# A five-stage transformer tower on eight cores: attention values in halves, strided roundings, a norm moved ahead of a block change, transposes in the last steps, paired hidden tiles

## The chip, the cores and the metric

The kernel runs on one Trainium2 chip, on all 8 of its cores. Each core computes one sequence of 512 tokens of 256 numbers by itself. The time is the device time of the slowest core: before the change 596.34 us, the median of 3 runs (595.28 to 597.41).

## The reference

```python
h = attention(x)                     # 16 heads of 16, softmax, out-projection, bias
n = layernorm(h)
h = h + delta_block(n)               # r = rms_norm(n): q, k, v, gate = r @ Wq, Wk, Wv, Wg (256 -> 8 x 128)
                                     # gated delta rule over 512 tokens, state 128 x 128 per head; @ Wo; relu^2 MLP
h = h + experts(layernorm(h))        # 8 experts of 352 hidden, top 2, softmax router, one shared expert
h = h + ssm_convolution(layernorm(h))    # K[h, l] = 2 Re sum_n Cw exp(dtA l), by rfft / irfft
p = layernorm(h) @ U1                # 256 -> 64
h = h + gelu(p @ V1 + b1) @ U2 @ V2 + b2     # 64 -> 1024 -> 64 -> 256
```

x is (8, 1, 512, 256) in f32. The filter K of the convolution depends on weights alone and is called "the taps" below.

## The kernel before, in words

The program is five blocks, one after another: `attention_stage`, `delta_stage`, the experts, `convolution_stage` and `low_rank_stage`. Inside a block every engine has a program of its own, written out by hand in the order in which it runs, and engines wait for each other on semaphores. At the end of a block all engines meet: none starts the next block before the last one, the sync engine's queue (SP) included, has finished this one.

**Attention.** Scores are made twice. `unit(u)` on TensorE makes a score tile with queries on the rows (`scores`, two products at `L780`), from which VectorE takes the row maximum (`L727`, one reduction per unit); there are 32 units, `FIRST` = 10 of them ahead of the steps, then `UNITS_IN[n]` in step n: 2, 2, 2, 4, six times 2, and none in the last six of the 16 steps. The maxima go by transposes (`L791`) and by a DMA into one more row of the stacked queries (`shifted[g]`); `SHIFT_IN` puts this into steps 3, 6 and 10. A step n handles four heads and 128 keys: `scoresT_of(n, 0)` and `scoresT_of(n, 1)` make a pair of transposed score tiles each (`scoresT`, two banks, `L805`), ScalarE makes the exponential of each (`L656`) into `probs`, and `values(n - 1)` multiplies the previous step's four exponentials by the values (`heads`, `L814`): four products of 32 output rows, each head on its own quarter of the rows.

**The taps** are computed under the attention, by `TapTables`. Angles of 2048 numbers per partition go through four fractions: VectorE rounds them (`L319`, "rounding"; `ROUNDS_BEFORE` = (4, 4, 10, 14) says ahead of which unit's reduction), POOL subtracts the rounded part (`L356`). ScalarE makes the sines in step `SINES_BEFORE` = 3 (`L245`) and the sizes' exponentials before the steps of `SIZES_BEFORE` = (0, 6, 6) (`L270`). POOL multiplies the tables. Then TensorE makes eight rounds of products (`L412`), each gathered into the `taps` tile: even rounds by VectorE, odd ones by ScalarE (`L436`), and SP stores it in eight DMAs (`L445`). The normalised values of head quads 0 and 1 (`HOPS` = 2) go through POOL (`L617`), after a round trip of their sums through DRAM on SP's queue.

**The start of the delta stage.** TensorE warms with 16 identity transposes (`WARM`, `L2010`). VectorE computes the norm of `resid` (`layer_norm`), POOL its root, TensorE transposes the rows (`L2014`), ScalarE rounds them to `RT_hi` and copies them to `RT`, VectorE makes `RT_lo` (`L1736`). `cut_weights(n)` on ScalarE rounds a weight matrix to its high part, `cut_rest` on VectorE makes the low part (`L1160`), and `project(n, t)` multiplies them in three passes (`L1829`). SP loads five small weights, waits until the taps are stored, loads Wv and Wg; Wk and Wq were loaded during the attention.

**The experts.** The last of four row tiles is normalised at the end of the delta stage (`residual_norm.vector(dve, 1, resid)`); the experts' block transposes all four, copies to `XT_hi` (`L2234`) and `XT`, and begins the products (`L2422`). Expert weights are cut on POOL (`ExpertWeights.cut`) one expert ahead.

**The last stage.** `up(f)` makes the hidden tile f (`L2741`), ScalarE its GELU, and one product with `u2` (`L2752`, 64 output rows) sums it into `rb`; `QT` and its row of ones times `v2` give the output (`L2759`).

## Time and profile before

| | us |
|---|---|
| time of the profiled execution | 601.51 |
| its span on the slowest core, core 1 | 599.7 |
| spans of cores 0 to 7 | 585.7, 599.7, 584.9, 590.1, 584.5, 597.4, 588.2, 596.3 |
| median of the runs | 596.34 |
| busy on core 1: PE / DVE / ACT / POOL | 495.4 (83%) / 323.6 (54%) / 268.5 (45%) / 188.7 (31%) |

The span is the time from the first to the last instruction of a core; 601.51 is the device time of the same execution. PE is TensorE's products and PEld its loads of weights, DVE is VectorE, ACT ScalarE, POOL GpSimd, SPq the queue on which the sync engine issues DMAs. PEclk is the granted clock of TensorE as a share of 2.4 GHz. In a row of the timeline, "[1.99 <-PE scoresT L805]" says that the engine had been idle for 1.99 us and that this line of PE released it.

### The profile page before, as it was taken

Reading aid. Unit: us, or ns where it says so; the run is one execution under the profiler, and the core shown is the slowest. Engines: PE = TensorE matmul, PEld = TensorE weight load, DVE = VectorE, ACT = ScalarE, POOL = GpSimd, SP = SyncE. Lnnn points to the kernel's source line nnn. Section 1 sums busy time; section 2 is a strip of 40 time slices with the busy share of each in tenths; the row PEclk is TensorE's granted clock in tenths of the full one; section 3 lists DMA queues with packets and bytes.
Section 4 is the critical chain, followed back from the end, with each engine's and each line's share of the span. In section 5 each row is a group of like instructions: output and inputs, shape, how many; then the busy total and the mean of one; then the engine's idle time right before and its main releaser. Section 6 shows DMA issues by size and latency. Waiting matters only on the chain. (4 is left out here: it accounts for less than half of the span.)

```text
span 599.7 us, 7698 instructions; the slowest of 8 cores (584.5 to 599.7 us)
## 1 busy us (share of the span) xinstructions
PE 495.4 (83%) x2818; PEld 364.2 (61%) x2818; DVE 323.6 (54%) x757; ACT 268.5 (45%) x470; POOL 188.7 (31%) x120
## 2 busy tenths in 40 slices
PE   7636577889479896868989799876899999998977
PEld 5312122226456674756968788754688888897832
DVE  0897424334366599877778544736544544532520
ACT  1434866452247886474435224145344554420032
POOL 3495999900024111010010101629354412001400
PEclk9955556558768999797999899978889999999979
DMA  4687000100240202710200102044294040000001
GB/s 120 179 207 219 0 2 3 37 0 1 36 168 0 46 9 56 251 20 2 60 4 1 19 1 96 1 134 151 61 323 156 29 89 3 1 2 2 0 0 35
DMA packets 38647, 37.84 MB, mean 63 GB/s; under 512 B 22671, under 2 KB 29370, under 8 KB 38610
## 3 DMA queue, kind: packets, MB, share of 16 engines
q1 hardware_dynamic: 38242, 36.77, 21.2%
q10 hardware_dynamic: 368, 0.59, 0.3%
q8 instruction: 22, 0.36, 0.2%
q14 instruction: 15, 0.12, 0.1%
HBM read 31.65 MB, written 5.28 MB: 62 GB/s over the span
## 5 line engine op out<-in xcount | busy, mean ns | idle before, releaser
L727 DVE TENSOR_REDUCE maxima<-scores 128x2 f32<-128x1024 f32 x32 | 37.3, 1215 | 34.7 <-PE scores L780 34.7
L805 PE MATMUL scoresT<-qstack,kstack 49*128 49x512 f32 x64 | 32.9, 772 | 24.0 <-ACT probs L656 17.9
L656 ACT ACTIVATE probs<-scoresT 128x512 f32<-128x512 f32 x64 | 34.7, 595 | 34.5 <-PE scoresT L805 34.5
L805 PEld LDWEIGHTS scoresT<-qstack,kstack 49*128 49x128 f32 x64 | 13.6, 278 | 57.2 <-ACT probs L656 27.3
L1233 POOL TENSOR_TENSOR ro<-osum,minus_half 128x8 f32<-128x8 f32 x4 | 6.5, 1636 | 130.4 <-DVE osum L1685 130.4
L2354 DVE SCALAR_TENSOR_TENSOR pre<-m_ups,b,up 128x512 f32<-128x512 f32 (+1 forms) x27 | 20.1, 745 | 50.0 <-ACT up L2265 49.8
L2265 ACT ACTIVATE up<-m_ups,b 128x512 f32<-128x512 f32 (+1 forms) x27 | 18.5, 686 | 53.9 <-PE m_ups L2428 53.9
L2422 PE MATMUL m_ups<-m_XT_hi,vg_hi 128*128 128x512 f32 (+1 forms) x60 | 26.9, 449 | 8.4 <-DVE pre L2354 7.5
L780 PE MATMUL scores<-kstack,qstack 48*128 48x512 f32 x64 | 19.6, 655 | 13.5 <-DVE maxima L727 7.4
L814 PE MATMUL heads<-probs,vones 128*32 128x512 f32 x128 | 30.7, 1025 | 0.0
L1264 ACT ACTIVATE qkvg<-g_front 128x512 f32<-128x512 f32 x32 | 18.5, 597 | 25.3 <-PE g_front L1829 25.2
L1621 DVE TENSOR_TENSOR ytmp<-yrow,mblk 128x60 f32<-128x60 f32 (+24 forms) x124 | 26.2, 212 | 5.8 <-DMA mblk<-g_blocks 1.1
L1622 DVE TENSOR_TENSOR yrow<-yrow,ytmp 128x60 f32<-128x60 f32 (+24 forms) x124 | 26.2, 211 | 4.3
L2422 PE MATMUL m_ups<-m_XT_hi,vg_lo 128*128 128x512 f32 (+1 forms) x60 | 25.9, 432 | 0.0
L2211 POOL TENSOR_TENSOR m_rest_lo<-w,m_rest_hi 128x512 fp32r<-128x512 f32 (+1 forms) x12 | 11.9, 1009 | 43.6 <-ACT m_rest_hi L2259 43.6
L2341 DVE TENSOR_TENSOR m_hT_lo<-pre,m_hT_hi 128x512 fp32r<-128x512 f32 (+1 forms) x27 | 20.4, 756 | 9.1 <-ACT pre L2251 9.1
L1229 POOL TENSOR_TENSOR rk<-norm,minus_half 128x8 f32<-128x8 f32 x4 | 6.6, 1640 | 55.0 <-DVE norm L1574 55.0
L780 PEld LDWEIGHTS scores<-kstack,qstack 48*128 48x128 f32 x64 | 9.6, 297 | 21.4 <-DVE maxima L727 13.3
L2406 PE MATMUL m_outs<-m_rest_hi,m_hT_hi 128*128 128x256 f32 (+1 forms) x72 | 20.7, 288 | 0.0
L2406 PE MATMUL m_outs<-m_rest_hi,m_hT_lo 128*128 128x256 f32 (+1 forms) x72 | 20.6, 286 | 0.0
L2406 PE MATMUL m_outs<-m_rest_lo,m_hT_hi 128*128 128x256 f32 (+1 forms) x72 | 20.4, 284 | 0.0
L2422 PEld LDWEIGHTS m_ups<-m_XT_hi,vg_hi 128*128 128x128 f32 (+1 forms) x60 | 12.2, 204 | 13.3 <-DVE pre L2354 7.5
(380 smaller groups left out, 1365.4 us busy)
## 6 DMA issues: line engine op xcount, KB each, us to landing
qkvg<-in_w SPq DMA_DIRECT2D x9, 704.0 KB, 7.4
w<-in_w2a SPq DMA_DIRECT2D x9, 256.0 KB
staged<-qk_hi SPq DMA_DIRECT2D x8, 256.0 KB, 5.3
mblk<-g_blocks SPq DMA_DIRECT2D x16, 128.0 KB, 2.8
room<-in_fwd SPq DMA_DIRECT2D x1, 2048.0 KB, 10.8
inv<-in_inv SPq DMA_DIRECT2D x1, 2048.0 KB, 15.7
staged<-qk_lo SPq DMA_DIRECT2D x4, 256.0 KB, 5.6
room<-in_Wk SPq DMA_DIRECT2D x1, 1024.0 KB, 7.5
```

What stands on the lines that cost most here:

```text
L656: act.activation(probs[:, n % RING, i, :], scoresT[:, i % 2, :], ACT.Exp, scale=0.25)\
L727: dve.tensor_reduce(maxima[:, t, 2 * p:2 * p + 2], scores[:, 2 * (u % 2):2 * (u % 2) + 2, :], AXX, ALU.max).then_inc(score_free, 1)
L780: mm = pe.matmul(scores[:, 2 * (u % 2) + j, :], qstack[rows, p, t * P:(t + 1) * P], kstack[rows, p, :], start=True, stop=True)
L805: pe.matmul(scoresT[:, i % 2, :], kstack[rows, p, t * P:(t + 1) * P], qstack[rows, p, :], start=True, stop=True).then_inc(scoreT_full, 1)
L814: mm = pe.matmul(heads[32 * i:32 * i + 32, g % 2, :], vones[:, t, 4 * g + i, :], probs[:, n % RING, i, :], start=(t == 0), stop=(t == NJ - 1))
L1264: act.activation(heads(to, f), split(front[:, f, :]), ACT.Silu).then_inc(fb[f].free, 1)
L1621: inv(dve, dve.tensor_tensor(ytmp[:, 0:r, 0:n], known, coupling, ALU.mult))
L1622: inv(dve, dve.tensor_tensor(yrow[:, 0:r, j + 1:], yrow[:, 0:r, j + 1:], ytmp[:, 0:r, 0:n], ALU.subtract))
L2341: dve.tensor_tensor(hT_lo[0:s, e % 2, m, :], pre[0:s, k, :], hT_hi[0:s, e % 2, m, :].bitcast(F32), ALU.subtract).then_inc(hid_done, 1)
L2354: dve.scalar_tensor_tensor(out=pre[0:s, k, :], in0=ups[0:s, k, 1, :], scalar=b13[0:s, e, 1, m:m + 1], in1=up[0:s, k, :], op0=ALU.add, op1= ...
L2406: mm = pe.matmul(outs[:, k, j // 2, (j % 2) * D:(j % 2 + 1) * D], a[0:rows, k, m, j * P:(j + 1) * P], b[0:rows, m, :], start=(m == 0 and i ...
L2422: pe.matmul(ups[0:s, k, i, :], a[e % weights.RING][:, i, c, cols], XT_hi[:, c, :], start=(c == 0 and a is weights.hi), stop=False)
```

## The change

**1. The taps' roundings.** All four roundings read and write transposed views of their tiles, thus with a stride; the second runs four units later, the fourth two units earlier. The sizes' exponentials go to steps 7 and 8. SP fetches the second half of the stacked heads behind the wait for the first shift, and waits for the second shift ahead of the next loads.

```diff
-        dve.tensor_scalar(self.whole[k % 2], self.angles[n], self.MAGIC, -self.MAGIC, ALU.add, ALU.add)\
-           .then_inc(self.round_done, 1)
+        dve.tensor_scalar(self.whole[k % 2].rearrange("p b c -> p c b"), self.angles[n].rearrange("p b c -> p c b"),
...
-    SINES_BEFORE, SIZES_BEFORE = 3, (0, 6, 6)
...
+            sp.wait_ge(shifted[0], 2 * 16)
             fetch(sp, 1, 0)
-            sp.wait_ge(shifted[0], 2 * 16)
+            sp.wait_ge(shifted[1], 2 * 16)
...
-            ROUNDS_BEFORE = (4, 4, 10, 14)
+            ROUNDS_BEFORE = (4, 8, 10, 12)
```

**2. The steps.** `values` takes a half: 256 of the 512 columns, so that a step has eight products in the place of four, and a half stands behind each pair of transposed scores. In a step with units one stands between the halves. In the last six steps `fill` issues three identity transposes into the free `scores` tile. `heads_full` and `probs_free` are signalled by the second half.

```diff
-            def values(n):
+            def values(n, half):
                 g, t = n // NJ, n % NJ
+                cols = slice(half * S // 2, (half + 1) * S // 2)
                 if t == 0:
                     pe.wait_ge(max_done, g + 1)
                 for i in range(4):
                     pe.wait_ge(scoreT_free, 4 * n + i + 1)
-                    mm = pe.matmul(heads[32 * i:32 * i + 32, g % 2, :], vones[:, t, 4 * g + i, :],
-                                   probs[:, n % RING, i, :], start=(t == 0), stop=(t == NJ - 1))
-                mm.then_inc(heads_full if t == NJ - 1 else probs_free, 1)
+                    mm = pe.matmul(heads[32 * i:32 * i + 32, g % 2, cols], vones[:, t, 4 * g + i, :],
+                                   probs[:, n % RING, i, cols], start=(t == 0 and half == 0), stop=(t == NJ - 1),
+                                   skip_group_check=True)
+                if half == 1:
+                    mm.then_inc(heads_full if t == NJ - 1 else probs_free, 1)
...
+            def fill(count):
+                for _ in range(count):
+                    pe.transpose(scores[:, 0, 0:P], ident[:, :], ident[:, :])
...
             for n in range(STEPS):
+                some = list(range(at, at + UNITS_IN[n]))
+                at += UNITS_IN[n]
                 scoresT_of(n, 0)
                 if n > 0:
-                    values(n - 1)
+                    values(n - 1, 0)
                 if n == SINES_BEFORE:
-                    for u in range(at, at + UNITS_IN[n]):
-                        unit(u)
+                    values(n - 1, 1)
+                    while some:
+                        unit(some.pop(0))
+                if some:
+                    unit(some.pop(0))
+                elif FILLED:
+                    pe.wait_ge(score_free, at)
+                    fill(FILLED)
                 if n in SHIFT_IN:
                     maxima_of(SHIFT_IN[n])
                 scoresT_of(n, 1)
-                if n != SINES_BEFORE:
-                    for u in range(at, at + UNITS_IN[n]):
-                        unit(u)
-                at += UNITS_IN[n]
-            values(STEPS - 1)
+                if n > 0 and n != SINES_BEFORE:
+                    values(n - 1, 1)
+                while some:
+                    unit(some.pop(0))
+            for half in range(2):
+                values(STEPS - 1, half)
```

On TensorE, in attention steps 9 to 12 (`scores` is the unit's tile, `scoresT` the transposed pair, `heads<-probs,vones` the values), the order was:

```order
L780 MATMUL scores<-kstack,qstack 128x512 x4
L805 MATMUL scoresT<-qstack,kstack 128x512 x2
L814 MATMUL heads<-probs,vones 32x512 x4
L791 MATMUL heads<-ident,maxima 4x128 x4
L805 MATMUL scoresT<-qstack,kstack 128x512 x4
L814 MATMUL heads<-probs,vones 32x512 x4
L805 MATMUL scoresT<-qstack,kstack 128x512 x4
```

and is now, in the same place:

```order
L849 MATMUL scores<-kstack,qstack 128x512 x2
L874 MATMUL scoresT<-qstack,kstack 128x512 x2
L884 MATMUL heads<-probs,vones 32x256 x4
L910 MATMUL scores<-ident 128x128 x3
L860 MATMUL heads<-ident,maxima 4x128 x4
L874 MATMUL scoresT<-qstack,kstack 128x512 x2
L884 MATMUL heads<-probs,vones 32x256 x4
L874 MATMUL scoresT<-qstack,kstack 128x512 x2
L884 MATMUL heads<-probs,vones 32x256 x4
L910 MATMUL scores<-ident 128x128 x3
```

The second pair of a step stood right behind the first pair and the whole values product; now half a values product and the transposes stand between the pairs, and each pair has half a product behind it.

**3. The next norm in the attention's block.** `FirstNorm` is the delta stage's `layer_norm`, taken over word for word, with its root on POOL; VectorE runs it right behind `resid`. All gathers from round 1 on are ScalarE's. The eight stores go to `StoredTaps` and into the delta stage.

```diff
     def store(self, sp, taps):
-        sp.wait_ge(self.gathered_v, self.ROUNDS // 2)
-        sp.wait_ge(self.gathered_s, self.ROUNDS // 2)
...
         for j in range(4):
             for i in range(2):
-                sp.dma_start(to[j, :, :, i, :], self.taps[LA * j:LA * (j + 1), :, i, :]).then_inc(self.stored, 16)
...
+    def wait(self, eng):
+        eng.wait_ge(self.stored, 8 * 16)
...
+    def vector(self, dve, resid):
...
+        for j in range(NT):
+            ins = dve.bn_stats(stats[:, j, :], resid[:, j, :])
...
+        dve.tensor_scalar(var[:, 1, :], diff[:, :], 1.0 + RMS_EPS, RMS_EPS * LN_EPS, ALU.mult, ALU.add)\
+           .then_inc(self.asked, 1)
+        dve.wait_ge(self.rooted, 1)
+        for j in range(NT):
+            dve.tensor_scalar(self.rows[:, j, :], resid[:, j, :], mean[:, j:j + 1], rs[:, 1, j:j + 1],
...
+    def pool_root(self, pool, minus_half):
+        pool.wait_ge(self.asked, 1)
...
-            tables.store(sp, taps)
...
+            first_norm.pool_root(pool, minus_half)
...
-            for n in range(1, tables.ROUNDS, 2):
+            for n in range(1, tables.ROUNDS):
                 tables.scalar_gather(act, n, round_banks(n))
...
-            for n in range(2, tables.ROUNDS, 2):
-                tables.vector_gather(dve, n, round_banks(n))
+            dve.wait_ge(out_done, 2)
+            first_norm.vector(dve, resid)
```

On SP's queue, from the attention's end on (`taps` are the stores, `room<-in_Wv` and `RU<-in_Wg` the projections' weights), the order was:

```order
L445 DMA taps<-room 512x1x32 x8
L464 UNCONDITIONAL_BRANCH
L1163 UNCONDITIONAL_BRANCH
L1166 DMA wab<-in_wab 128x2x16
L1167 DMA dtb<-in_dtb 128x8
L1168 DMA alog<-in_alog 128x8
L1169 DMA upto<-in_upto 128x128
L1170 DMA beyond<-in_beyond 128x128
L1171 DMA ones<-in_ones 128x128
L1172 DMA past<-in_past 128x128
L886 DMA room<-in_Wv 128x2x1024
L886 DMA RU<-in_Wg 128x2x1024
```

and is now:

```order
L532 UNCONDITIONAL_BRANCH
L1240 UNCONDITIONAL_BRANCH
L1243 DMA wab<-in_wab 128x2x16
L1244 DMA dtb<-in_dtb 128x8
L1245 DMA alog<-in_alog 128x8
L1246 DMA upto<-in_upto 128x128
L1247 DMA beyond<-in_beyond 128x128
L1248 DMA ones<-in_ones 128x128
L1249 DMA past<-in_past 128x128
L464 DMA taps<-room 512x1x32 x8
L971 DMA RU<-in_Wg 128x2x1024
L971 DMA room<-in_Wv 128x2x1024
```

The branches are the change of block. The stores moved from ahead of it to behind the seven small loads, and Wg and Wv changed places.

**4. The start of the delta stage.** The rows are transposed ahead of the warming; VectorE copies `RT`, ScalarE only rounds `RT_hi`; Wk is cut in two halves, and the first half of a projection waits for the first half alone.

```diff
+        def cuts(n):
+            return [slice(f * BANK, (f + 1) * BANK) for f in range(2)] if n == K_ else [slice(0, GD)]
+
...
+            for k, cols in enumerate(cuts(n)):
+                eng.wait_ge(hi_done, turn + k)
+                eng.tensor_tensor(wq_lo[n][:, :, cols], wq_whole(n)[:, :, cols], wq_hi[n][:, :, cols].bitcast(F32),
...
-            sp.wait_ge(taps_stored, 8 * 16)
+            stored_taps.store(sp, taps)
+            projections.load(sp, w, G_)
+            stored_taps.wait(sp)
+            for c in range(ND):
+                fb[c].wait_full(sp, ("RT", c))
             projections.load(sp, w, V_)
-            projections.load(sp, w, G_)
...
+            fb[0].wait_full(act, ("RT", 0))
+            act.activation(RT_hi[:, 0, :], front[:, 0, :], ACT.Copy).then_inc(rt_read, 1)
+            act.wait_ge(rt_copied, 1)
+            act.activation(RT_hi[:, 1, :], front[:, 1, :], ACT.Copy).then_inc(fb[1].free, 1)
             cut_weights(K_)
-            for c in range(ND):
-                fb[c].wait_full(act, ("RT", c))
-                act.activation(RT_hi[:, c, :], front[:, c, :], ACT.Copy)
-                act.activation(RT[:, c, :], front[:, c, :], ACT.Copy).then_inc(fb[c].free, 1)
...
-            layer_norm()
-            cut_rest(dve, K_, 1)
+            for c in (1, 0):
+                if c == 1:
+                    fb[c].wait_full(dve, ("RT", c))
+                else:
+                    dve.wait_ge(rt_read, 1)
+                ins = dve.tensor_copy(RT[:, c, :], front[:, c, :])
+                ins.then_inc(rt_copied if c == 1 else fb[c].free, 1)
             for c in range(ND):
                 fb[c].wait_emptied(dve, ("RT", c))
                 dve.tensor_tensor(RT_lo[:, c, :], RT[:, c, :], RT_hi[:, c, :].bitcast(F32), ALU.subtract)\
                    .then_inc(rt_cut, 1)
+            cut_rest(dve, K_, 1)
...
             def project(n, t, parts=(0, 1)):
-                pe.wait_ge(wq_cut[n], 1)
                 for f in parts:
+                    pe.wait_ge(wq_cut[n], f + 1 if n == K_ else 1)
...
+            for c in range(ND):
+                for j in range(NT):
+                    pe.wait_ge(first_norm.rows_done, j + 1)
+                    mm = pe.transpose(front[:, c, j * P:(j + 1) * P], Rn[:, j, c * P:(c + 1) * P], ident[:, :])
...
             for i in range(WARM):
                 pe.transpose(tri[:, 3, 0:P], ident[:, :], ident[:, :])
-            for c in range(ND):
-                for j in range(NT):
-                    pe.wait_ge(rn_done, j + 1)
-                    mm = pe.transpose(front[:, c, j * P:(j + 1) * P], Rn[:, j, c * P:(c + 1) * P], ident[:, :])
```

TensorE's order there was (`g_front` holds the transposed rows and the projections, `g_tri` takes the warming):

```order
L464 UNCONDITIONAL_BRANCH
L1814 UNCONDITIONAL_BRANCH
L2010 MATMUL g_tri<-ident 128x128 x16
L2014 MATMUL g_front<-ident,O 128x128 x8
L1829 MATMUL g_front<-kq_hi,RT_hi 128x512 x2
L1829 MATMUL g_front<-kq_lo,RT_hi 128x512 x2
```

and is now:

```order
L532 UNCONDITIONAL_BRANCH
L1876 UNCONDITIONAL_BRANCH
L2074 MATMUL g_front<-ident,room 128x128 x8
L2077 MATMUL g_tri<-ident 128x128 x16
L1891 MATMUL g_front<-kq_hi,RT_hi 128x512 x2
L1891 MATMUL g_front<-kq_lo,RT_hi 128x512 x2
```

The eight transposes of rows and the 16 of the identity changed places.

**5. The experts.** POOL makes the low part of a cut in four pieces. The last row tile is normalised in the experts' block. TensorE transposes the first three tiles, then ten times the identity, then the last tile; ScalarE copies in the same parts. `compare` is split in two (`ties`), the choice starts one tile later, and a function table is loaded ahead of its use.

```diff
-        pool.tensor_tensor(self.lo[e % self.RING], self.whole[e % 2], self.hi[e % self.RING].bitcast(F32),
-                           ALU.subtract).then_inc(self.cut_done, 1)
+        for i in range(2):
+            for c in range(ND):
+                ins = pool.tensor_tensor(self.lo[e % self.RING][:, i, c, :], self.whole[e % 2][:, i, c, :],
+                                         self.hi[e % self.RING][:, i, c, :].bitcast(F32), ALU.subtract)
+        ins.then_inc(self.cut_done, 1)
```

```diff
+    WARM = 10
...
+                    act.wait_ge(x_rows, c + 1)
+                    act.activation(XT_hi[:, c, early], ups[:, c, 0, early], ACT.Copy)
...
+                        act.preload_act_table_set("silu_and_others")
...
+                norm.vector(dve, 1, resid)
...
+                norm.wait(pe, 0, NJ - 1)
...
+                    transpose_sequence(pe, ups[:, c, 0, :], norm.x, c, ident, range(NJ - 1)).then_inc(x_rows, 1)
+                for i in range(WARM):
+                    pe.transpose(outs[:, 0, 0, 0:P], ident[:, :], ident[:, :])
...
-                    transpose_sequence(pe, ups[:, c, 0, :], norm.x, c, ident).then_inc(hb[c].full, 1)
+                    transpose_sequence(pe, ups[:, c, 1, :], norm.x, c, ident, range(NJ - 1, NJ)).then_inc(hb[c].full, 1)
```

**6. The last stage.** `v2` is held twice, and the bias on its own. Its products (`yb`, one row of ones) run ahead of the hidden tiles. These go in pairs: two `up`, then two products with `u2`, the second into rows 64 to 127 of `rb`.

```diff
-                for f in range(NFT):
-                    h_h[f % 2].wait_emptied(pe, t, f)
-                    if f + 2 < NFT:
-                        up(f + 2)
-                    mm = pe.matmul(rb[0:RANK, 1, :], u2[:, f, :], H[:, f, :], start=(f == 0), stop=(f == NFT - 1))
...
+                        pe.matmul(yb[:, k, j * D:(j + 1) * D], weights.ones[:, :], weights.b2[:, :],
+                                  start=(j == 0), stop=False, skip_group_check=True)
+                for f in range(0, NFT, 2):
+                    for i in range(2):
+                        h_h[i].wait_emptied(pe, t, f + i)
+                        if f + 2 < NFT:
+                            up(f + 2 + i)
+                    for i in range(2):
+                        mm = pe.matmul(rb[i * RANK:(i + 1) * RANK, 1, :], u2[:, f + i, :], H[:, f + i, :],
+                                       start=(f == 0), stop=(f == NFT - 2))
+                mm.then_inc(r_h[1].full, 1)
+                r_h[1].wait_emptied(pe, t)
+                for k in range(2):
+                    for j in range(2):
                         mm = pe.matmul(yb[:, k, j * D:(j + 1) * D], QT[:, (2 * k + j) * P:(2 * k + j + 1) * P],
-                                       v2[:, :], start=True, stop=True)
```

## Rows read from the trace of the kernel before

**Rows 1.** the page's head: the span and the spread of the cores.

```profile
span 599.7 us, 7698 instructions; the slowest of 8 cores (584.5 to 599.7 us)
```

**Rows 2.** Timeline, core 1, a last-six step: start, length (us), engine, line, out<-in, xcount [idle<-releaser].

```profile
119.38 0.79 PE L805 MATMUL scoresT<-qstack,kstack 49*128 49x512 f32 x2
...
120.21 1.08 ACT L656 ACTIVATE probs<-scoresT 128x512 f32<-128x512 f32 x2 [1.99 <-PE scoresT L805]
...
120.95 1.19 PE L805 MATMUL scoresT<-qstack,kstack 49*128 49x512 f32 x2 [0.78 <-ACT probs L656]
...
122.07 1.93 PE L814 MATMUL heads<-probs,vones 128*32 128x512 f32 x8
...
123.93 0.79 PE L805 MATMUL scoresT<-qstack,kstack 49*128 49x512 f32 x2
```

**Rows 3.** Timeline, core 1, a step with score units.

```profile
60.28 1.05 PE L780 MATMUL scores<-kstack,qstack 48*128 48x512 f32 x4
...
60.95 2.35 DVE L727 TENSOR_REDUCE maxima<-scores 128x2 f32<-128x1024 f32 x2 [1.06 <-PE scores L780]
...
61.16 0.29 PEld L805 LDWEIGHTS scoresT<-qstack,kstack 49*128 49x128 f32 x1 [0.55 <-ACT probs L656]
```

**Rows 4.** Windows: us, busy of PE, PEld, DVE, ACT, POOL; PEclk, DMA share, GB/s.

```profile
120.00:130.00 10.00, 7.85 (x27) 2.15 (x25) 4.77 (x4) 5.03 (x10) 0.00 (x0) 0.50 0.00 0
```

**Rows 5.** Timeline, core 1, the tap tables' chain and the bare prices of its neighbours.

```profile
44.74 5.44 DVE L319 TENSOR_SCALAR k_q<-k_coarse 128x2048 f32<-128x2048 f32 x1 [1.25 <-POOL k_pz L356]
...
49.10 0.79 PE L805 MATMUL scoresT<-qstack,kstack 49*128 49x512 f32 x2 [6.08 <-DMA qstack<-negmax]
...
50.26 4.54 POOL L356 TENSOR_TENSOR k_coarse<-k_coarse,k_q 128x2048 f32<-128x2048 f32 x1 [1.16 <-DVE k_q L319]
...
58.67 1.22 DVE L319 TENSOR_SCALAR k_q<-k_coarse 128x2048 f32<-128x2048 f32 x1
...
59.96 4.53 POOL L356 TENSOR_TENSOR k_coarse<-k_coarse,k_q 128x2048 f32<-128x2048 f32 x1 [5.17 <-DVE k_q L319]
...
64.53 3.74 ACT L245 ACTIVATE k_q<-k_coarse 128x2048 f32<-128x2048 f32 x1 [1.62 <-POOL k_coarse L356]
...
76.58 0.60 ACT L656 ACTIVATE probs<-scoresT 128x512 f32<-128x512 f32 x1
...
116.94 2.50 POOL L617 TENSOR_TENSOR valsT<-wqkv,xT 128x512 f32<-128x512 f32 x2 [0.18 <-DMA xT<-sums]
...
170.13 2.29 DVE L1160 TENSOR_TENSOR kq_lo<-room,kq_hi 128x2048 fp32r<-128x2048 f32 x1
```

**Rows 6.** Timeline, core 1, the size exponentials and the last values products.

```profile
89.30 3.71 ACT L270 ACTIVATE k_coarse<-k_coarse 128x2048 f32<-128x2048 f32 x2
...
138.31 2.61 PE L814 MATMUL heads<-probs,vones 128*32 128x512 f32 x8
```

**Rows 7.** Windows, core 1, around the warming transposes of the delta stage.

```profile
166.00:168.00 2.00, 1.69 (x9) 1.31 (x7) 0.95 (x7) 1.24 (x1) 1.15 (x2) 0.61 0.16 29
168.00:170.00 2.00, 0.69 (x3) 0.33 (x3) 1.16 (x4) 0.00 (x0) 0.80 (x1) 1.00 0.86 232
```

**Rows 8.** Timeline, core 1, from the last gather to the first projection.

```profile
157.08 1.11 ACT L436 ACTIVATE room<-scoresT 32x128 f32<-32x128 f32 x4 [1.33 <-PE scoresT L412]
...
158.27 5.24 SPq L445 DMA_DIRECT2D taps<-room  x8
...
164.06 3.63 PE L2010 MATMUL g_tri<-ident 128*128 128x128 f32 x16 [7.03 <-PEq L464]
...
173.83 1.19 PE L1829 MATMUL g_front<-kq_hi,RT_hi 128*128 128x512 f32 x2 [2.79 <-DVE RT_lo L1736]
```

**Rows 9.** Timeline, core 1, the first product of the experts.

```profile
396.72 0.77 PE L2422 MATMUL m_ups<-m_XT_hi,vg_hi 128*128 128x512 f32 x1 [0.86 <-ACT m_XT_hi L2234]
```

**Rows 10.** Timeline, core 1, two of the four pairs of hidden tiles.

```profile
585.90 1.07 PE L2752 MATMUL f_r<-H,u 128*64 128x512 f32 x2
...
587.56 1.07 PE L2752 MATMUL f_r<-H,u 128*64 128x512 f32 x2
```

157 lines of the change are left out of this document (87 added, 70 removed).

## The prediction

> **What bounds the kernel now.** I read the cores first. The time is that of the slowest of eight [rows 1]; it is core 1, and all terms below are made on it. The profiled execution took 601.5 us around a span of 599.7; the median of the runs shown is 596.3, so 5.2 us come off at the end.
>
> Then the timeline of the attention steps. In the last six steps no score units are left, and a step still takes 4.55 us (119.38 to 123.93 in [rows 2]). The rows are a ring of waits: a pair of transposed scores starts, its exponential starts 0.83 us later, 0.74 us after that the next pair may start, 1.12 us later PE reaches the values product, and that takes 1.86 us during which the next pair, though its bank is free, stands behind it on PE. ACT needs only 4 x 0.54 = 2.2 us per step. In the steps with units the period is the same; there PE also spends 0.88 us on two units, and waits 0.55 us for ACT [rows 3]; DVE needs 2.35 us for its two reductions. All this is at the lower clock: granted 0.50 of 2.4 GHz, thus 1.2 GHz, from 120 to 130 us [rows 4].
>
> Then POOL in the same stretch. It makes the filter tables one after another and sits idle there only twice, 1.16 and 5.17 us, both times for a rounding on DVE [rows 5]. The sines on ACT start when POOL's fourth fraction is done (64.53), and the attention steps stand still until 76.58.
>
> Last the block changes and the end: SP issues eight stores of taps for 5.24 us while every other engine is idle [rows 8]; the experts' first products run at 1.2 GHz [rows 9]; in the last stage every hidden tile costs 1.66 us on PE, about 1.0 of it the `L2752` product, which uses 64 of 128 output rows [rows 10].
>
> **The change part by part.**
>
> *Roundings.* The second goes from ahead of unit 4 to unit 8, the fourth from 14 to 12, and all four read and write with a stride. Their price is not in the trace. Below it is 1.2 us, the unhindered contiguous one; above it 5.44, the same instruction beside a POOL instruction of 4.5 [rows 5]. I take 2.3, the row of a 2048-element DVE instruction with two inputs [rows 5]. Then POOL's third fraction follows its second without the 1.16, and the fourth rounding, now two units earlier, is done before POOL asks: both idle times go, **6.3 us**, and the sines begin at 58.2. For that the first three steps must be through by then: their first score came at 49.10 behind the shifts' DMA, and the wait for the sines' angles was still 1.62 at its end [rows 5], so they were through at 62.9. With the second rounding out of the way of units 4 to 7, and the fetch of the second half of the heads now issued behind that DMA and not ahead of it, I expect that score 3 to 5 us earlier: they end at about 58.
>
> The row of 5.44 shows a rounding held while POOL works. The Trainium skill, "VectorE: DVE Perf Modes", section "What auto-detection actually checks", gives the two-port mode to a single source and a result in SBUF whose outermost dimensions are even, whatever the step; the strided roundings would stay in it, be held as before, and the sum would be the fifth rival's. No run so far shows which.
>
> *Values in halves, units between them.* A values product becomes two of 256 columns, about 0.93 us each at 1.2 GHz, one behind each pair. With a unit (0.44) a half step costs PE 0.59 + 0.93 + 0.44 = 1.96, a step 3.92 against 4.55. In the last six steps the first half has the fill, three transposes at 3.63 / 16 = 0.23 each [rows 8]: 0.59 + 0.93 + 0.68 = 2.20; the second is bound by the ring, 0.83 + 0.74 = 1.57; a step 3.77. With the sines in step 3 behind us, 7 x 0.63 + 6 x 0.78 = 9.1 us. The two size exponentials, 3.7 us bare in one step now [rows 6], go to two steps and lie partly in ACT's 1.8 us of slack: 1.5 more. So 10.6 us if the clock stays low.
>
> At 2.4 GHz PE's share of a step falls under 2.0 us, and ACT (2.2) and DVE (2.35) bound it at about 2.4: 2.15 less for each of 13 steps, 28, less 2 for the stretch in which core 1 had the high clock already: 26. Does it rise? PE's wait of each step goes, so its work becomes denser than anywhere in this stage before. Core 1 rose to 1.00 right after 16 identity transposes in a row, 0.61 and then 1.00 [rows 7], and fell again in the waits that follow. Each shift of maxima (steps 3, 6, 10) and each size exponential still stalls PE. I take the high clock for two steps in five: 10.6 + 0.4 x 15.4 = **16.8 us**, bounds 10.6 and 26.
>
> The doubled matmul count costs issue time and weight loads of 32 columns; I cost it at nothing: the eight in [rows 2] take 1.93 us for four passes of 512 columns at 1.2 GHz, 1.7, so loads and issue lie beside them already. If it doesn't, see the third rival.
>
> *Norm in the same block, gathers all on ACT, stores behind the block.* DVE's norm (6 us, from the block's start at 164.06 to `kq_lo` at 170.13) now lies beside the gathers. ACT does seven rounds at 1.11 us plus some 0.24 of hand-over [rows 8]; it ends at about 159.4 in the old times against 158.2, but the 5.24 us of stores and their start leave the path: the next block starts at about 159.9 for 164.06, **4.2 us**.
>
> *Start of the delta stage.* Its first projection stood 9.8 us behind the block's start [rows 8]: table load, norm, POOL's root, transposes, four copies, and the rounding of all of Wk. Now, estimated from the same rows: eight transposes at 0.23 to 1.8; DVE's two copies (a quarter of 2.29 each and a start) to 3.2; ACT's second RT_hi at the same time and half of Wk to 4.1; DVE's two RT_lo to 4.5 and half of the 2.29 for Wk's low part: 5.7. That is **4.1 us**. The 16 warming transposes now end where the projection starts, so the first 12 wide products and the gates' small ones meet a clock already up: **2.4 us** (12 x 0.2, from 0.43 to 0.22 each, 512 columns at 1.2 and at 2.4 GHz). SP's queue has seven weight loads, then the eight stores, then Wg, the wait for the stores, and Wv. Wv is issued some 9 us later against the block's start; its rounding on ACT stands behind four projections and two turns, which I take as cover. The fourth rival has the price if that is gone.
>
> *Experts.* The last norm goes behind the block change, three quarters of the transposes and copies ahead of it, and ten warming transposes between. The first twelve products then run at 0.22 instead of 0.43 us: **2.5 us**. Its bounds are nothing (the warming comes too late) and 4 (the norm's chain hidden as well). POOL's cut in four pieces: nothing, PE is the busy engine there; should a piece be late, PE waits for the whole cut as before.
>
> *Last stage.* Two `L2752` products run side by side in the two column halves: 8 x 1.0 become 4 x 1.0, and the switches between the two kinds of matmul halve: 1.66 x 2 = 3.3 becomes 2.1 per pair, 1.2 x 3 + 1.9 for the last, 5.5. The four bias products ahead of them, 256 columns each, are half a `L2752` product each, 2.0 us, of which I put half into the wait for the first GELU: 1.0 lost, and 0.5 back since PE doesn't cool. **5.0 us**.
>
> Sum: 6.3 + 16.8 + 4.2 + 6.5 + 2.5 + 5.0 = 41.3. 601.5 - 41.3 = 560.2, less 5.2 is **555.0 us**.
>
> **Rivals.**
>
> *The fill and the denser steps leave the clock low.* For it: in the first step, and all through those with units up to the sines, a pair took the 0.79 us of the last steps, thus 1.2 GHz, though PE waited only 0.55 us in each [rows 3, 5]. Against it: [rows 7]. Then the steps give 10.6, the delta stage 4.1, the experts 2.0, the end 4.5: 31.7, so 564.6. The Trainium skill, "TensorE: Matmul & The Clock Gate", Part 4, says that transposes do not count as PE being busy in the same way, which would make the fill useless and this rival the forecast. The trace disagrees: nothing but transposes ran on PE ahead of the 1.00 in [rows 7].
>
> *High clock nearly throughout.* The steps end, instead of at 140.9 [rows 6], at 140.9 - 6.3 - 26 = 108.6, and then POOL is the bound: its last multiplication ends at 116.94 + 2.5 - 6.3 = 113.1 [rows 5], and PE must have it to project quads 0 and 1. That hands back some 2.3: 48 us in all, 548.
>
> *The column groups stop overlapping, and it ends slower.* Four heads' products share PE's columns side by side: eight of 512 columns in 1.93 us [rows 2]. If halves of 256, each with its own small load, ran one after another, a half would take four times 0.97 instead of 0.97, 2.9 more, times 32: 93 us lost, 560 + 93 - 5 = 648. It decides from 41 / 32 = 1.3 us per half upward. Nothing in the rows speaks for it.
>
> *SP's new order bites.* Stores of 128-byte rows ahead of Wg and Wv, Wk and Wq loads beside the sums' small DMAs: if Wv comes late, ACT stands in its rounding with all behind it. It decides at over 20 us of delay; 10 us lost, 565.
>
> *The roundings are still held beside POOL.* At 5.4 each, the third ends at 50.1 and the fourth, behind two units' reductions, at 57.9, where POOL wants it at 54.7: 1.0 and 3.2 us of its idle time stay, 4.2 of the 6.3. That gives 559.
>
> **How the numbers follow.** Forecast 0.42, low clock 0.20, high clock 0.18, held roundings 0.10, SP's order 0.07, slower 0.03. The predicted time is the forecast's, 555. The range reaches over the high-clock rival's 548 with 2 more at the experts' bound, and over the low clock's 564.6 with unknown costs at their upper ends (roundings 4.2, the experts' gain at nothing beyond that): 546 to 570. About 0.3% is what a measurement of this kernel can tell from no change; faster 0.96, within it 0.01, slower 0.03.
>
> **What would show it.** Right: a steady unit step of 3.9 us at 0.50 and 2.4 at 1.00; a last-six step of 3.8 or 2.4; POOL without idle time from its first fraction to its last; sines at 58 on core 1; the next block right behind the gathers; the first projection 5.7 us into it; pairs of hidden tiles every 2.1 us. Wrong: roundings of over 4 us; granted 0.50 in all of the last six steps (the first rival); PE waiting for POOL's `valsT` ahead of the projection (the second); values of over 2 us per half (the third); ACT idle ahead of `vg_hi` for a DMA (the fourth).

## The result, and the profile after

The changed kernel takes 575.43 us, the median of 4 runs (573.73 to 580.79), beside 595.92 us before: a ratio of 0.9668, 95% interval 0.9602 to 0.9734. It is faster by 20.5 us. The forecast was 555.0 us with a range of 546 to 570: the sign was right, the size was forecast at twice what came, and the measured time lies 5.4 us above the range.

The page's head, and two rows of the view of the cores, say first that the end is no longer set by the same core:

```profile
span 573.5 us, 8084 instructions; the slowest of 8 cores (560.3 to 573.5 us)
```

```profile
core 1: 571.2 us, clock 0.869
...
core 4: 573.5 us, clock 0.856
```

Core 1, on which the sum of the forecast was made, ended at 599.7 us [rows 1] and now ends 28.5 us earlier; core 4 ended at 584.5 and gained 11.0. So one core is a poor scale, and what follows is told in medians over the eight cores, each taken from its core's own trace. The median core ended at 589.1 us and ends at 568.3: 20.8 us less, which is the gain of the runs. By stretch:

| Stretch, median of 8 cores | before | after | gain | forecast |
|---|---|---|---|---|
| start to the first sine of the taps | 62.5 | 63.0 | -0.5 | 6.3 |
| steps behind the sines, to the last values | 62.3 | 59.0 | 3.3 | 16.8 |
| `resid` to the next block | 13.4 | 9.1 | 4.3 | 4.2 |
| block to the first projection | 9.8 | 6.0 | 3.8 | 4.1 |
| first projection to the stage's last product | 213.1 | 214.1 | -1.0 | 2.4 |
| from there to the experts' first product | 6.4 | 5.5 | 0.9 | 0 |
| the experts' products | 131.5 | 121.0 | 10.5 | 2.5 |
| last stage | 25.8 | 25.3 | 0.5 | 5.0 |

Two terms all but failed to come, a third came at a fifth of its size, and the largest gain was forecast at a quarter. Medians of stretches need not add up: the gains sum to 21.8, with 20.8 on the median core. Six cores of the trace of before have a stretch of 10 to 15 us at granted 0.81 in the experts' products. On core 0 it is 15.2 us long, and the products take 131.6 us; on core 2, which had none, 129.9, with the same waits to within 0.1 us. So about 1 us of the 10.5, by my estimate from these cores, is the clock's and not the change's. Of the experiments further down, some ran on a chip that had one die at a disturbed clock; there ratios leave such runs out, and stages are read on the other cores.

**The tap tables.** The timeline of core 4, with start and length in us, engine, line and tiles:

```profile
39.08 2.64 DVE L331 TENSOR_SCALAR k_q<-k_sines 128x2048 f32<-128x2048 f32 x1
...
39.37 6.58 POOL L368 TENSOR_TENSOR k_pz<-k_pz,k_q 128x2048 f32<-128x2048 f32 x1
...
46.05 6.67 DVE L331 TENSOR_SCALAR k_q<-k_coarse 128x2048 f32<-128x2048 f32 x1 [2.21 <-POOL k_pz L368]
...
52.80 4.53 POOL L368 TENSOR_TENSOR k_coarse<-k_coarse,k_q 128x2048 f32<-128x2048 f32 x1 [2.37 <-DVE k_q L331]
...
53.77 0.80 PE L849 MATMUL scores<-kstack,qstack 48*128 48x512 f32 x2 [4.19 <-DVE maxima L796]
...
54.77 4.89 DVE L331 TENSOR_SCALAR k_q<-k_coarse 128x2048 f32<-128x2048 f32 x1
...
59.73 4.52 POOL L368 TENSOR_TENSOR k_coarse<-k_coarse,k_q 128x2048 f32<-128x2048 f32 x1 [2.40 <-DVE k_q L331]
...
63.06 1.28 ACT L257 ACT_TABLE_LOAD   x1
...
64.36 3.77 ACT L257 ACTIVATE k_q<-k_coarse 128x2048 f32<-128x2048 f32 x1
```

These rows answer to [rows 5]. A rounding that starts alone takes 2.64 us, and the POOL instruction that starts 0.3 us later takes 6.58 in the place of 4.5: it stood still until the rounding was done. The next starts after POOL and takes 6.67, a wait of about 4.4 and then its own time. So a rounding is still held beside POOL, and it now holds POOL as well. POOL idles 2.37 and 2.40 us ahead of its last two fractions, where [rows 5] had 1.16 and 5.17. The first scores of the steps did come earlier, by 4.5 us in the median; the sines did not.

The rows show a second way in which the roundings hold the sines back. They stand on VectorE ahead of the units' reductions, and TensorE waits for these: 4.19 us ahead of the scores at 53.77, and 2.54 ahead of those at 60.71. The first three steps take 19.6 us in the median, 12.1 before. ScalarE loads the sines' table only when the third step's exponentials are done, and that load ends at 64.34 on core 4, POOL's last fraction at 64.25. On all eight cores ScalarE comes last by 0.1 us. So both paths to the sines hang on the fourth rounding, and each alone would have kept them where they are. The roundings' new places in the order (`ROUNDS_BEFORE`) and SP's new order were not tried by themselves; no run separates them.

**The steps.** First a step with units, then one of the last six, both on core 4 at the lower clock:

```profile
84.10 0.79 PE L849 MATMUL scores<-kstack,qstack 48*128 48x512 f32 x2
84.70 0.62 PE L874 MATMUL scoresT<-qstack,kstack 49*128 49x512 f32 x2
85.25 1.08 PE L884 MATMUL heads<-probs,vones 128*32 128x256 f32 x8
86.26 0.79 PE L849 MATMUL scores<-kstack,qstack 48*128 48x512 f32 x2
...
121.78 0.79 PE L874 MATMUL scoresT<-qstack,kstack 49*128 49x512 f32 x2
...
122.51 1.08 PE L884 MATMUL heads<-probs,vones 128*32 128x256 f32 x8
...
123.52 1.02 PE L874 MATMUL scoresT<-qstack,kstack 49*128 49x512 f32 x2
...
124.47 1.08 PE L884 MATMUL heads<-probs,vones 128*32 128x256 f32 x8
...
125.48 0.90 PE L910 MATMUL scores<-ident 128*128 128x128 f32 x3
...
126.32 0.79 PE L874 MATMUL scoresT<-qstack,kstack 49*128 49x512 f32 x2
```

Read the starts: TensorE stands idle nowhere. The ring of waits of [rows 2] is all but gone, and TensorE is the bound. A rest of the ring is hidden in the row at 123.52: the second product of this pair starts 0.23 us behind the first, when ScalarE has emptied its bank; in the pair at 121.78 the two start together. And each piece is longer than the forecast had it. A unit costs 0.60 us (forecast 0.44), half the values 1.01 (0.93), the transposes 0.84 (0.68), a pair of scores 0.55 behind a unit, and 0.73 and 0.95 in the last steps (0.59). Half a unit step is 2.16 us and not 1.96; one of the last steps is 4.54 and not 3.77. A last step took 4.55 before.

The windows of two cores, core 4 and then core 0, in the same ten microseconds (us; busy and count of PE, PEld, DVE, ACT, POOL; granted clock; DMA share; GB/s):

```profile
core 4: us, PE busy (x) PEld busy (x) DVE busy (x) ACT busy (x) POOL busy (x), PEclk, DMA share, GB/s
120.00:130.00 10.00, 10.00 (x55) 3.55 (x54) 4.78 (x4) 5.24 (x10) 0.00 (x0) 0.50 0.00 0
...
120.00:130.00 10.00, 9.79 (x78) 4.30 (x77) 4.17 (x5) 5.46 (x11) 0.00 (x0) 1.00 0.01 2
```

Core 4 is busy without a gap at 0.50, thus 1.2 GHz; core 0 runs the same program at 2.4, and its step takes 3.1 us. In the last three steps three cores of eight have the high clock; on core 0 the stretch above lies in them.

**The block change and the delta stage** (core 4; [rows 8] is before):

```profile
158.27 1.28 ACT L1497 ACT_TABLE_LOAD   x1 [0.27 <-PEq L532]
...
158.31 1.94 PE L2074 MATMUL g_front<-ident,room 128*128 128x128 f32 x8 [1.47 <-PEq L532]
...
161.59 5.69 SPq L464 DMA_DIRECT2D taps<-room  x8
...
164.30 0.70 PE L1891 MATMUL g_front<-kq_hi,RT_hi 128*128 128x512 f32 x2 [0.89 <-DVE kq_lo L1237]
...
171.78 0.70 PE L1891 MATMUL g_front<-kq_hi,RT_hi 128*128 128x512 f32 x2 [2.69 <-ACT qkvg L1342]
```

ScalarE waits 0.27 us at the change where it stood for some 6, the eight stores lie behind seven loads, and the projection starts 6.0 us into the block. Its first two products take 0.70 where [rows 8] had 1.19: the clock is up.

**The last stage**, core 4:

```profile
554.87 3.16 PE L2834 MATMUL f_y_out<-b,f_ones 1*128 1x256 f32 x8
557.96 0.80 PE L2823 MATMUL f_hps<-PT,f_v_hi 128*128 128x512 f32 x1
...
563.21 1.08 PE L2842 MATMUL f_r<-H,u 128*64 128x512 f32 x4
...
565.35 2.13 PE L2842 MATMUL f_r<-H,u 128*64 128x512 f32 x8
```

A pair of hidden tiles takes 565.35 - 563.21 = 2.14 us, for twice the 1.66 of [rows 10]. The bias ahead of them costs 3.1, most of it at the lower clock.

**The experts.** Here the trace of before has to be read once more, at a place that the forecast passed over. Core 1, before:

```profile
411.27 3.50 POOL L930 TENSOR_TENSOR m_rest_lo<-qkvg,m_rest_hi 128x1408 fp32r<-128x1408 f32 x1
...
412.09 2.74 DVE L2308 TENSOR_TENSOR score<-lg,small 128x32 f32<-128x32 f32 x1
...
416.89 0.80 PE L2422 MATMUL m_ups<-m_XT_hi,vg_hi 128*128 128x512 f32 x1 [4.51 <-DVE pre L2354]
...
418.06 3.53 POOL L930 TENSOR_TENSOR vg_lo<-qkvg,vg_hi 128x1408 fp32r<-128x1408 f32 x1
...
418.45 3.42 DVE L2315 TENSOR_TENSOR gt<-biased 128x256 f32<-128x256 f32 x1
```

A product of 32 elements per partition takes 2.74 us: it ends with the POOL instruction beside it (414.77 and 414.83). A comparison of 256 elements takes 3.42. `pre`, for which TensorE waits, stands behind them on VectorE. After the change, core 4:

```profile
397.17 4.54 POOL L1017 TENSOR_TENSOR m_rest_lo<-qkvg,m_rest_hi 128x352 fp32r<-128x352 f32 x4
...
399.43 0.52 DVE L2380 TENSOR_TENSOR score<-lg,small 128x32 f32<-128x32 f32 x1
...
403.43 0.41 DVE L2387 TENSOR_TENSOR gt<-biased 128x256 f32<-128x256 f32 x1
```

The product of 32 elements takes 0.52 beside POOL's four pieces, the comparison 0.41. Not all such waits are gone: the next comparison, of 256 elements too, takes 2.25 us from 403.77 on, beside POOL's other instructions, which were not cut. The view of waits on TensorE in this stage (in all, times, longest) says what that was worth; before on core 1, then after on core 4:

```profile
PE m_ups L2422 <- DVE pre L2354: 7.5, 3, 4.5
```

```profile
PE m_ups L2502 <- ACT pre L2306: 0.7, 1, 0.7
```

The 7.5 us of waits are gone (the longest wait of core 1 is the 4.51 at 416.89; over the eight cores the waits for VectorE's `pre` were 5.2 to 7.9 us). With them went most of the time at granted 0.50: in this stage it fell from a median of 12.8 us to 3.4.

### The profile page after: what moved, and what is told of

Read it like the earlier page. It is cut to its first block and busy times, and to the rows that moved or that the text cites. A ratio compares the mean times of both kernels' runs of the same rounds, so it can differ in the third digit from the quotient of the medians.

```text
span 573.5 us, 8084 instructions; the slowest of 8 cores (560.3 to 573.5 us)
## 1 busy us (share of the span) xinstructions
PE 491.5 (86%) x2985; PEld 366.2 (64%) x2985; DVE 323.9 (56%) x748; ACT 271.0 (47%) x485; POOL 198.2 (35%) x147
## 3 DMA queue, kind: packets, MB, share of 16 engines
q1 hardware_dynamic: 38326, 36.84, 22.4%
## 5 line engine op out<-in xcount | busy, mean ns | idle before, releaser
L849 PE MATMUL scores<-kstack,qstack 48*128 48x512 f32 x64 | 24.2, 753 | 19.2 <-DVE maxima L796 12.0
L874 PE MATMUL scoresT<-qstack,kstack 49*128 49x512 f32 x64 | 26.5, 706 | 10.7 <-ACT probs L725 7.4
L884 PE MATMUL heads<-probs,vones 128*32 128x256 f32 x256 | 33.8, 626 | 0.0
L2415 DVE TENSOR_TENSOR m_hT_lo<-pre,m_hT_hi 128x512 fp32r<-128x512 f32 (+1 forms) x27 | 23.3, 863 | 7.3 <-ACT pre L2322 7.3
L874 PEld LDWEIGHTS scoresT<-qstack,kstack 49*128 49x128 f32 x64 | 12.4, 290 | 21.6 <-ACT probs L725 12.2
L2502 PE MATMUL m_ups<-m_XT_hi,vg_hi 128*128 128x512 f32 (+1 forms) x60 | 24.6, 410 | 0.7 <-ACT pre L2306 0.7
L2502 PE MATMUL m_ups<-m_XT_hi,vg_lo 128*128 128x512 f32 (+1 forms) x60 | 24.3, 406 | 0.0
L1017 POOL TENSOR_TENSOR vg_lo<-qkvg,vg_hi 128x352 fp32r<-128x352 f32 x20 | 20.5, 1058 | 0.4
L2486 PE MATMUL m_outs<-m_rest_hi,m_hT_hi 128*128 128x256 f32 (+1 forms) x72 | 20.5, 284 | 0.0
L775 DVE RECIPROCAL rall<-heads 128x256 f32<-128x256 f32 (+1 forms) x3 | 6.9, 2288 | 23.9 <-PE heads L884 23.9
## 6 DMA issues: line engine op xcount, KB each, us to landing
room<-in_fwd SPq DMA_DIRECT2D x1, 2048.0 KB, 10.6
```

The lines of the kernel that those rows point to most:

```text
L849: mm = pe.matmul(scores[:, 2 * (u % 2) + j, :], qstack[rows, p, t * P:(t + 1) * P], kstack[rows, p, :], start=True, stop=True)
L874: pe.matmul(scoresT[:, i % 2, :], kstack[rows, p, t * P:(t + 1) * P], qstack[rows, p, :], start=True, stop=True).then_inc(scoreT_full, 1)
L884: mm = pe.matmul(heads[32 * i:32 * i + 32, g % 2, cols], vones[:, t, 4 * g + i, :], probs[:, n % RING, i, cols], start=(t == 0 and half == ...
L1017: ins = pool.tensor_tensor(self.lo[e % self.RING][:, i, c, :], self.whole[e % 2][:, i, c, :], self.hi[e % self.RING][:, i, c, :].bitcast(F ...
L2415: dve.tensor_tensor(hT_lo[0:s, e % 2, m, :], pre[0:s, k, :], hT_hi[0:s, e % 2, m, :].bitcast(F32), ALU.subtract).then_inc(hid_done, 1)
L2486: mm = pe.matmul(outs[:, k, j // 2, (j % 2) * D:(j % 2 + 1) * D], a[0:rows, k, m, j * P:(j + 1) * P], b[0:rows, m, :], start=(m == 0 and i ...
```

## The experiments

All are edits of the changed kernel, except 6 and 7, which are edits of the kernel before.

**1. Contiguous roundings.**

```diff
-        dve.tensor_scalar(self.whole[k % 2].rearrange("p b c -> p c b"), self.angles[n].rearrange("p b c -> p c b"),
+        dve.tensor_scalar(self.whole[k % 2], self.angles[n],
```

> The changed kernel with its four roundings contiguous again. Theory (VectorE and POOL exclude each other in these instructions, whatever the step; the stride only makes the rounding itself 1.3 us longer and then holds POOL for 2.1 more): the two roundings that stand beside POOL take 5.4 instead of 6.7 us, POOL's first fraction 4.5 instead of 6.6, and the sines start 3 to 4 us earlier, at a median of 59 to 60 over the cores instead of 63.0; time 3 us lower. Rival (the stride frees the roundings from POOL, the place in the order holds the tables back): the roundings get longer than 6.7 us or POOL idles more, and the sines start at 63 or later; time the same or higher.

Measured: ratio to before 0.9576 (0.9543 to 0.9609), with 0.9668 for the changed kernel; the sines start at 58.7 us in the median, 4.3 earlier. On core 4:

```profile
42.43 3.50 DVE L331 TENSOR_SCALAR k_q<-k_coarse 128x2048 f32<-128x2048 f32 x1
...
46.01 4.52 POOL L368 TENSOR_TENSOR k_coarse<-k_coarse,k_q 128x2048 f32<-128x2048 f32 x1 [1.16 <-DVE k_q L331]
...
56.45 3.78 ACT L257 ACTIVATE k_q<-k_coarse 128x2048 f32<-128x2048 f32 x1
```

Started 2.1 us into POOL's instruction, the rounding takes 3.50: the rest of that instruction and 1.1 of its own. POOL waits 1.16 each time and not 2.4. The theory holds; the stride was a loss of 4.3 us. The steps ahead of the sines are shorter with it, and on seven of eight cores ScalarE's table load still ends last, 0.2 us behind POOL. The ratios differ by more, some 5.5 us, and part of that is chance of the clock: step 10 to the last values took 26.5 us here and 28.6 with the change, by the same program.

**2. No transposes in the last steps.**

```diff
-    FILLED = 3
+    FILLED = 0
```

> The changed kernel with no identity transposes in the last six steps. Theory (TensorE is the bound of these steps now, and the transposes only cost their 0.83 us each wherever the clock stays at 1.2 GHz): a low step goes from 4.53 to about 3.7 us, the median from step 10 to the last values from 28.6 to 25 us, time 2 to 4 us lower. Rival (the transposes are what lets the clock rise on cores 0, 2 and 6, where a step takes 3.0): without them no core has the high clock in the last steps, these three take 3.7 instead of 3.0, and the gathers behind run at the lower clock too; time the same or higher.

Measured: 570.19 us, ratio 0.957 (0.9546 to 0.9594). Step 10 to the last values takes 24.8 us instead of 28.6. Core 4:

```profile
121.46 0.79 PE L874 MATMUL scoresT<-qstack,kstack 49*128 49x512 f32 x2
...
123.19 1.03 PE L874 MATMUL scoresT<-qstack,kstack 49*128 49x512 f32 x2
...
125.16 0.79 PE L874 MATMUL scoresT<-qstack,kstack 49*128 49x512 f32 x2
```

A step is 125.16 - 121.46 = 3.7 us, on all eight cores, none of them with the high clock in the last three steps. Both sides saw something true: the transposes are what raises the clock there, as the rival said, and they cost more than they bring, as the theory said. The profiles of the other runs bear the first out. In the six without transposes (before, and experiments 2, 3, 6, 7 and 15) no core has the high clock in steps 13 and 14; in the nine with three transposes 0 to 6 of eight cores have it, so that the three of the changed kernel are one draw of many. (The edit also takes out three transposes in step 3, where TensorE waits for the sines anyway.)

**3. Whole values, no transposes.** `values(n)` of before, in the order of the change:

```diff
-                    values(n - 1, 0)
+                    values(n - 1)
...
-                if n > 0 and n != SINES_BEFORE:
-                    values(n - 1, 1)
```

> The changed kernel without the transposes and with each values product whole again (512 columns, behind the first pair of scores); units and roundings stay. To be read against the run with halves and without the transposes (570.2 us, 3.7 us per last step, 24.8 us from step 10 to the last values). Theory (the halves are what shortens the last steps at the lower clock): a last step takes 4.55 us as before the change, that stretch 29 to 30 us, the steps with units stay within 0.3 us of their 4.3 to 4.5, time 574 to 576. Rival (the order of the units and the transposes did it, the halves nothing): 24.8 us and 570.

Measured: two runs took 578.39 and 580.90 us, 8 us or more above experiment 2; 31.2 us from step 10 to the last values, 4.6 per last step. Against 24.8 with halves, the halves are worth 6.4 us there. One part of the expectation missed: at the lower clock steps with units took 4.9 to 5.1 us, probably since a unit between the pairs without halves to go with it only lengthens the ring.

**4. The router's work of before, POOL's pieces kept.**

```diff
-                    if 2 <= n <= 5:
-                        (scores, compare, ties, choose)[n - 2]()
+                    if 1 <= n <= 3:
+                        (scores, compare, choose)[n - 1]()
```

(and no early load of the silu table)

> The changed kernel with the router's work of before: scores, compare and choose behind hidden tiles 1 to 3 in three parts, no early load of the silu table; POOL's cut stays in four pieces. Theory (it is the four pieces that took TensorE's waits out of the experts): from the experts' first product to their last 121 to 123 us, as in the changed kernel (121.0), time within 2 us. Rival (the spread router did it): back towards 131.5 us, time 8 to 10 us higher.

**5. POOL's low part in one instruction, the spread router kept.**

```diff
-        for i in range(2):
-            for c in range(ND):
-                ins = pool.tensor_tensor(self.lo[e % self.RING][:, i, c, :], self.whole[e % 2][:, i, c, :],
+        pool.tensor_tensor(self.lo[e % self.RING], self.whole[e % 2], self.hi[e % self.RING].bitcast(F32),
```

> The changed kernel with POOL's low part of an expert's weights in one instruction of 1408 columns again instead of four of 352; the router's work stays spread. Theory (short VectorE instructions wait behind the whole POOL instruction, as the 32-element score product of 2.74 us and the comparison of 3.42 us did before): the experts' products take 126 us or more instead of 121.0, TensorE waits for the `pre` of VectorE again, time 5 to 9 us higher. Rival (the spread router did it): 121 to 123 us, time within 2 us.

Measured, 4 and 5: the experts' products take 126.0 and 127.0 us instead of 121.0; times 578.67 (ratio 0.9702, 0.9668 to 0.9736) and 577.44 (0.9682, 0.9645 to 0.9720). TensorE's waits, router of before on core 4, then one cut on core 5:

```profile
PE m_ups L2499 <- DVE pre L2425: 3.4, 2, 2.0
```

```profile
PE m_ups L2499 <- DVE pre L2425: 4.0, 2, 3.7
```

Neither theory nor rival alone: in the stage, each edit is worth 5 to 6 us when the other is there. My theory in 4, that the pieces had done it all, fell. The runs' times do not show this: by the ratios they went up by 2.0 and 0.8 us, and the interval of the changed kernel alone is 4 us either way. In the profile of 5 other stretches came out short, the steps from the tenth on at 24.5 us for 28.6 and the last stage at 23.0 for 25.3, both by the clock. So the claim rests on the stage, where all eight cores of 4 (124.7 to 129.9 us) and of 5 (125.9 to 128.1) lie above all eight of the changed kernel (120.8 to 122.6). The router's edit has parts that no run separates: its work in four portions for three, one tile later, and the early load of the table.

**6. The kernel before, with POOL's four pieces alone.**

```diff
-        pool.tensor_tensor(self.lo[e % self.RING], self.whole[e % 2], self.hi[e % self.RING].bitcast(F32),
+        for i in range(2):
+            for c in range(ND):
+                ins = pool.tensor_tensor(self.lo[e % self.RING][:, i, c, :], self.whole[e % 2][:, i, c, :],
```

> The kernel before with one edit: POOL makes the low part of an expert's weights in four instructions of 352 columns in the place of one of 1408. Theory (VectorE's short instructions no longer stand behind 3.5 us of POOL): the experts' products take 125 to 127 us in the place of a median of 131.5, time 4 to 6 us lower than before (590 to 592). Rival (the pieces help only with the router spread as well): 130 us or more, time within 1.5 us of before.

Measured: 593.95 us, ratio 0.9945 (0.9912 to 0.9978); the products take a median of 128.3 us for 131.5. The gain of 3.2 is between the two expectations, and about 1 of it is the clock of the trace of before, as said above. The pieces help alone, and less than half as much as with the spread router.

**7. The kernel before, with pieces, spread router and silu table, no warming.**

```diff
+        for i in range(2):
+            for c in range(ND):
...
+                        act.preload_act_table_set("silu_and_others")
...
-                    if 1 <= n <= 3:
+                    if 2 <= n <= 5:
```

> The kernel before with two edits of the change in the experts: POOL's cut in four pieces, the router's work spread over hidden tiles 2 to 5 with the silu table loaded early. No warming, the norm where it was. Theory (pieces and spread router together are the gain, the warming is worth little): the experts' products take 121 to 123 us in the place of 131.5, time 8 to 10 us under the kernel before. Rival (the warming carries the clock on which the rest depends): 125 us or more.

Measured: 122.4 us, 9.1 of the 10.5 (both count the 1 us of that clock). What is left is the entry: the first twelve products, with the wait behind them, take 7.3 us in this run as on most cores before, 6.1 with the change. Two runs took 587.9 and 590.6 us, beside 596.1 to 599.0 of before on that chip. The theory holds.

**8. No warming transposes in the experts.**

```diff
-    WARM = 10
+    WARM = 0
```

> The changed kernel without the ten identity transposes ahead of the experts' last row tile. Theory (they raise the clock ahead of the first products, worth up to 12 x 0.2 us): from the end of the delta stage's products to the last of the experts' 1 to 2.5 us longer than in the changed kernel (5.5 + 121.0). Rival (the transposes of the rows raise it as well, or the products do so within a microsecond): within 0.5 us.

Read on cores 0, 1, 6 and 7: 5.5 us to the first product, 121.4, 120.9, 120.9 and 122.8 us of products, with 120.8 to 122.6 in the changed kernel. The rival holds: nothing. The first product on core 6:

```profile
373.24 0.50 PE L2502 MATMUL m_ups<-m_XT_hi,vg_hi 128*128 128x512 f32 x1 [0.69 <-ACT pre L2306]
```

The starts of the first twelve products tell why. With the warming (changed kernel, core 4) they follow each other after 0.31 and 0.24 us, then eight times 0.42 or 0.43, 512 columns at 1.2 GHz, then 0.23. Without it (core 0) they follow after 0.56, six times 0.43, then 0.30 and three times 0.23 or 0.24. Six cores have one such stretch of 3.4 us at 1.2 GHz in this stage, with and without the warming; on core 4 and core 0 it lies at another place among the products and costs the same. On cores 2, 3, 6 and 7 the clock is up at the first product without the warming too (0.31 us to the second). With it two cores, 3 and 7, have all twelve at 2.4 GHz, and their stage takes 120.8 and 122.6 us all the same.

**9. No warming transposes in the delta stage.**

```diff
-            for i in range(WARM):
-                pe.transpose(tri[:, 3, 0:P], ident[:, :], ident[:, :])
```

> The changed kernel without the 16 identity transposes ahead of the delta stage's first projection. Theory (the first projection is faster by the raised clock, but TensorE then waits for ScalarE's `qkvg` the longer): the second and third projection start at most 1 us later without them, and from the first product to the last of the stage 214 to 215 us, as with them (214.1). Rival (the forecast: 12 products of 0.2 us each): the stage 2 us or more longer.

Measured: 214.8 us for 214.1. The second projection starts 9.3 us behind the first on every core, 7.5 with the transposes; so the warming is worth 1.8 there. More is saved on the products themselves, and part of it waited away: with the transposes TensorE waits 2.69 us for ScalarE's `qkvg` ahead of the second projection (core 4), without them 0.44. The sixth projection starts 33.3 to 34.7 us behind the first, with the transposes 31.5 to 33.2, and at the end of the stage 0.7 us is left. The theory's "at most 1 us" was too low for the second projection and right for the stage.

**10. The last stage of before.** One hidden tile at a time, the bias as a row of ones.

```diff
-                for f in range(0, NFT, 2):
+                for f in range(NFT):
...
+                    mm = pe.matmul(rb[0:RANK, 1, :], u2[:, f, :], H[:, f, :], start=(f == 0), stop=(f == NFT - 1))
```

> The changed kernel with the last stage of before: hidden tiles one by one, the bias as a row of ones in the last product. Theory (the pairs save 4.8 us of products, and the four bias products ahead of the hidden tiles give most of it back, 3.2 us at the lower clock): from the stage's first product to its end 25 to 26.5 us on most cores against 22.2 to 25.4, a time 0 to 2 us higher. Rival (the pairs save what was forecast, other cores hide it): 5 us higher on every core at the same clock.

Measured: 576.41 us, ratio 0.9673 (0.9653 to 0.9694), thus the changed kernel's time; 23.5 to 26.5 us in the stage, median 25.0, with 25.3 for the change. The theory holds: the pairs' gain and the bias's cost cancel.

**11. The bias products ahead of the wait for `PT`.**

```diff
                 mm.then_inc(r_h[0].full, 1)
+                pe.wait_ge(ones_done, 1)
+                for k in range(2):
+                    y_h[k].wait_free(pe, t)
+                    for j in range(2):
+                        pe.matmul(yb[:, k, j * D:(j + 1) * D], weights.ones[:, :], weights.b2[:, :],
...
                 r_h[0].wait_emptied(pe, t)
```

> The changed kernel with the four bias products of the last stage ahead of the wait for PT (1.42 us in the trace) in the place of behind the first two hidden tiles. Theory (they cost 3.2 us at the lower clock where they stand and hide 0.4; in the wait they hide 1.4): the last stage 1 us shorter at the same clock, and a chance that the clock stays up for the hidden tiles; time 0 to 2 us lower. Rival (the products delay the hidden tiles by as much as they save): last stage within 0.3 us of the changed kernel's at the same clock.

Measured: the stage takes 19.9 to 22.6 us, median 22.4 (25.3 with the change). Core 6:

```profile
548.58 1.99 PE L2822 MATMUL f_y_out<-b,f_ones 1*128 1x256 f32 x8
550.50 0.50 PE L2829 MATMUL f_hps<-PT,f_v_hi 128*128 128x512 f32 x1
```

The eight products take 1.99 us at the higher clock in the place of 3.16, end where the wait ended, and the wait is gone. The gain is 2.9 us, more than the 1 expected, and the clock accounts for the rest: the time at granted 0.50 in the stage fell from a median of 10.7 us to 6.8, worth half of the 3.9. Two runs took 573.3 and 574.6 us.

**12. POOL's angles in pieces, on top of contiguous roundings.**

```diff
-            pool.tensor_tensor(self.angles[n], self.angles[n], self.whole[k % 2], S_).then_inc(self.fraction_done, 1)
+            for b in range(0, LB, LB // 4):
+                some = slice(b, b + LB // 4)
+                ins = pool.tensor_tensor(self.angles[n][:, some, :], self.angles[n][:, some, :],
+                                         self.whole[k % 2][:, some, :], S_)
```

> The changed kernel with contiguous roundings, and with POOL's three products and four fractions of the taps' angles in four instructions of 512 columns each. Theory (a rounding then waits at most one piece of 1.1 us): roundings of 1.3 to 2.4 us beside POOL, a median start of the sines 1 to 3 us ahead of the 58.7 of the contiguous roundings alone, less what the 21 more POOL instructions cost in starts; time 0 to 3 us under 572. Rival (the starts eat it): sines at 58.7 or later, no gain.

Measured: 573.91 us, ratio 0.963 (0.9607 to 0.9652), with 0.9576 (0.9543 to 0.9609) for the contiguous roundings alone. On core 4:

```profile
48.14 10.86 POOL L373 TENSOR_TENSOR k_coarse<-k_coarse,k_q 128x512 f32<-128x512 f32 x8
...
48.28 2.21 DVE L331 TENSOR_SCALAR k_q<-k_coarse 128x2048 f32<-128x2048 f32 x1 [1.43 <-POOL k_sines L373]
```

The roundings fell to 2.21 us as expected, and the two fractions in eight pieces take 10.86 us for the 2 x 4.53 of whole ones; 1.0 of it is one piece held by the rounding in its turn. The sines start 18.1 us behind the first scores instead of 16.4. The rival holds: here POOL is the bound of the chain, since ScalarE stands ready for 3.7 us ahead of the sines, and pieces lengthen it.

**13. Six transposes per last step.**

```diff
-    FILLED = 3
+    FILLED = 6
```

> The changed kernel with six identity transposes per last step in the place of three. Theory (transposes raise the clock only on some cores, and what they add is paid in full at the lower clock): low steps take 4.5 + 3 x 0.25 = 5.3 us, and still some cores stay low in all of them. Rival (three were too few; six keep TensorE busy enough on every core): all cores come to 3.0 to 3.4 us per step.

Measured: 575.04 us (ratio 0.965, 0.9579 to 0.9721), 26.4 us from step 10 to the last values. Low steps take 5.2 to 5.4 us, and every core reaches the high clock for its last three to five steps, at 3.2 to 3.6 us each. Core 0, windows as above:

```profile
118.00:124.00 6.00, 6.00 (x31) 3.17 (x31) 0.00 (x0) 2.17 (x4) 2.03 (x2) 0.50 0.00 0
126.00:132.00 6.00, 5.88 (x48) 2.88 (x44) 4.78 (x4) 3.56 (x7) 0.00 (x0) 0.98 0.00 0
```

The rival is right about the clock, and still it does not pay: 3.5 us at 2.4 GHz is hardly less than the 3.7 of the same step without transposes at 1.2.

**14. Three plain products of the identity in the place of three transposes.**

```diff
-                    pe.transpose(scores[:, 0, 0:P], ident[:, :], ident[:, :])
+                    pe.matmul(scores[:, 0, 0:P], ident[:, :], ident[:, :], start=True, stop=True)
```

> The changed kernel with three plain products of the identity with itself in the place of the three transposes (same operands, same sizes). Theory (a transpose counts for the clock like any product, and it is TensorE's pauses for ScalarE that decide): the clock rises on as many cores as with transposes, 3 to 5 of 8, the low step being longer by what the product costs more. Rival (transposes don't count): the clock is high in the last steps on all or nearly all cores.

Measured: low steps of 5.3 us, as with six transposes; six cores have the high clock in steps 13 and 14, core 1 has it in step 15 alone and core 0 never. The count rests on this one profile and is weak: three transposes gave 0 to 6 of eight cores over nine profiles. It gives no sign that products raise the clock more readily than transposes do, and does not exclude it.

**15. The three edits together.** Contiguous roundings, `FILLED = 0`, the bias products early.

```diff
-        dve.tensor_scalar(self.whole[k % 2].rearrange("p b c -> p c b"), self.angles[n].rearrange("p b c -> p c b"),
+        dve.tensor_scalar(self.whole[k % 2], self.angles[n],
...
-    FILLED = 3
+    FILLED = 0
...
                 mm.then_inc(r_h[0].full, 1)
+                pe.wait_ge(ones_done, 1)
```

> The changed kernel with three edits in three places: contiguous roundings, no transposes in the last steps, and the four bias products of the last stage moved into TensorE's wait for PT. Theory (the three are independent, each in its own stage): 4.3 us from the sines, 3.8 from the last steps, 1 to 2 from the last stage, together 8 to 10 under the 575.4 of the changed kernel: 565 to 568. Rival (the sooner and denser attention ends behind POOL's tables, or the last stage's clock falls elsewhere): 569 or more, with TensorE waiting for `valsT` ahead of the projection.

Measured: ratio to before 0.9493 (0.9458 to 0.9529); three runs took 565.5 to 565.9 us. The sines start at 59.3, step 10 to the last values takes 24.7 us, the last stage 21.3, and `resid` is done 10.0 us behind the last values as before, so no wait for `valsT` came up. This kernel beats both: about 10 us under the changed one, 30 under the one before.

## Why the prediction was wrong

- **Roundings (6.3, measured -0.5).** The step "I take 2.3, the row of a 2048-element DVE instruction with two inputs" failed. It was the right number for a rounding that runs alone (2.64), and the rounding doesn't run alone. The fifth rival, held roundings, was the truth, at 6.7 us each and not 5.4; it was given one chance in ten. The trace of before held the answer: 5.44 us with 4.5 of POOL beside it [rows 5] says that one excludes the other, and nothing in a stride speaks against that. I then forecast for the rival that 2.1 of the 6.3 would survive; the stride's own 1.3 us, and POOL held in its turn, took that too. Experiment 1 shows the stride's part, 4.3 us. A second step failed: the first three steps were to "end at about 58". The first scores came 4.5 us earlier, as forecast, but the forecast kept the length of the steps behind them, and they took 19.6 us for 12.1, since TensorE waited for the reductions behind the roundings.
- **Steps (16.8, measured 3.3).** The mechanism was right: the ring of waits went but for 0.23 us, and the halves are worth 6.4 us in the last steps (experiment 3). The sizes were wrong. Pieces on TensorE were costed at little more than their columns, and in the rows a piece that follows another kind of product takes longer than that: 0.60 us for a unit of 0.44. The low step's second half was set by the ring, 1.57 us, and took 0.95 + 1.01 = 1.96 on TensorE; the first half took 2.58 for 2.20. The transposes were costed at 0.68 us a step and took 0.84. What was not asked is whether they pay: without them the forecast's own terms give a step of 2 x 1.57 = 3.14 us in the place of 3.77, and experiment 2 shows 3.8 us for them in all. And "the high clock for two steps in five" was a hope: no core had it for more than four whole steps of 13, cores 1, 3, 4 and 7 for none, and a step at that clock took 3.1 us and not 2.4. A TensorE that is busy without a gap for ten microseconds stayed at 1.2. The first rival, low clock, was right about the clock and too kind with its 10.6 us for the steps; without the transposes they gain 5.2.
- **Norm, gathers, stores (4.2, measured 4.3).** Right, with the order of its parts: on core 4, 1.5 lost on gathers, 5.8 gained at the block change.
- **Delta stage (6.5, measured 2.8).** The start came as forecast, 3.8 for 4.1. The 2.4 us of warmed products exist as 1.8 at the second projection, and 0.7 of them are left when the stage ends (experiment 9). The stage as a whole got 1.0 us longer; what lengthened it stays open. That Wv comes later showed no wait of its own for a DMA; the fourth rival did not occur.
- **Experts (2.5, measured 11.4 with the entry).** "POOL's cut in four pieces: nothing, PE is the busy engine there" failed. I read the stage by the busy share of TensorE, and not by its waits: on core 1, 7.5 us stood there. It is the one step that was wrong to the good side. The term that I did forecast, the warming, is worth nothing (experiment 8): the first twelve products got 1.2 us shorter, and do so without it.
- **Last stage (5.0, measured 0.5).** The pairs save 4 x (3.32 - 2.14) = 4.7 us, for 5.5 worked out. The bias products were costed at 2.0 us and half hidden. That is their price at the higher clock (experiment 11: 1.99); they took 3.1, mostly at the lower one, and hid 0.4. The time at granted 0.50 in the stage rose to 10 us or more on five cores, with 5.5 to 9.0 before. On the two cores whose clock stayed up, 0 and 3, the stage fell to 22.2.
- **Rivals.** In the second, 113.1 - 108.6 is 4.5 us, and the forecast hands back 2.3 without saying why; it did not come up. The third, that the column groups stop overlapping, was not seen: eight products of 256 columns take 1.01 us. POOL was never waited for ahead of the projection.

The range was too narrow because its upper end kept 10.6 us of the steps, the delta stage's start and most of the last stage in every case; that two terms could come to nothing and the largest come at a fifth, all at once, lay outside it.

The Trainium skill, "SBUF — State Buffer", section "Who interferes with whom", says that VectorE and POOL share a pair of ports: an instruction of VectorE in a two-port mode, or with two inputs in SBUF, and one of POOL shut each other out for a whole instruction, and the later one stands still. The traces agree: 6.67 us for a rounding of 2.6, 6.58 for a POOL instruction of 4.5, 2.74 for 32 elements. Had it been applied to every pair of such instructions in the trace of before, it would have turned both the roundings' and the experts' term. The Trainium skill, "TensorE: Matmul & The Clock Gate", Part 4, says that transposes do not count as busy in the same way; the runs do not bear this out, since six of them per step brought all eight cores to 2.4 GHz (experiment 13), and none got there in these steps without (experiment 2).

## What to carry to other kernels

Look for short VectorE instructions that take microseconds: if a POOL instruction ends with them, the price is POOL's length, and cutting POOL's instruction or moving the short one pays far beyond its own time, unless POOL itself is the bound of the chain. Work put in to keep a clock up has to be costed at the low clock, where it is paid in full, and compared with the same stretch without it. When the slowest core differs from run to run, make the sum on the median core and treat each core's clock as chance.

## What the runs showed of the hardware

- A rounding of 2048 elements with a stride takes 2.5 to 2.6 us alone, a contiguous one 1.2 to 1.3, and both exclude POOL: whichever starts second waits until the first is done (6.67 us for the strided one, 6.58 for a POOL instruction of 4.5).
- TensorE busy without a gap stayed at 0.50 for ten microseconds and more (120 to 130 us on core 4), while the same program on core 0 ran at 1.00. In steps 13 and 14, all eight cores were high with six transposes per step, 0 to 6 of eight with three (nine profiles), none without (six profiles).
- One of the last steps took 4.54 us at 1.2 GHz and still 3.1 at 2.4; with six transposes, 5.2 to 5.4 and 3.5. Doubling the clock did not halve the step.
